# A recurrent layer's state, split into two fp16 parts: the low part as a plain subtraction without a scale

**Trace summary.** How to read it: one execution, slowest core, us unless ns; L and a number is a source line. 1 busy time by engine, 2 the same in 40 slices (tenths; PEclk the granted TensorE clock), 3 DMA queues, 4 the chain that set the end, 5 groups by cost and what they waited for, 6 DMA issues and landing times.

```text
span 1274.1 us, 49061 instructions
## 1 busy us (share of the span) xinstructions
PE 1252.0 (98%) x19692; PEld 1016.2 (80%) x19692; DVE 977.8 (77%) x4775; ACT 570.1 (45%) x2449; POOL 654.0 (51%) x513
## 2 busy tenths in 40 slices
PE   9699999999999999999999999999999999999997
PEld 7588888888888888888888888888888888888875
DVE  7677777787777787777778777778777777877766
ACT  3134444444444444444444444444444444444432
POOL 4644555654555565455465555556545556555410
PEclk9699999999999999999999999999999999999999
DMA  8103322212322321232331232232133223123112
GB/s 167 33 3 68 68 52 68 65 28 63 68 57 64 69 48 39 68 68 52 69 68 25 62 69 56 64 68 50 37 68 68 52 69 68 33 55 68 26 28 51
DMA packets 139939, 73.46 MB, mean 58 GB/s; under 512 B 6976, under 2 KB 138176, under 8 KB 139712
## 3 DMA queue, kind: packets, MB, share of 16 engines
q1 hardware_dynamic: 139136, 70.35, 24.8%
q10 hardware_dynamic: 576, 0.00, 0.0%
HBM read 36.77 MB, written 33.55 MB: 55 GB/s over the span
## 4 chain that ended last, share of the span: by engine, by line
PE 96%; DVE 2%; issue 1%; POOL 1%; DMA 0%; SPq 0%; ACT 0%; POOLq 0%; DVEq 0%
PE mm_ps L643 21%; PE rec_ps L703 19%; PE mm_ps L645 18%; PE mm_ps L644 18%; PE rec_ps L684 17%; PE mm_ps L615 1%; DMA w_raw<-in_L_cond_weight_dram 0%; PE h_ps L634 0%; POOL x L251 0%; DVE x L333 0%; DVE xs L342 0%; POOL xs L239 0%; DVE x_t L421 0%; DVE wh_max L348 0%; DVE w_lo L337 0%
## 5 line engine op out<-in xcount | busy, mean ns | idle before, releaser
L541 ACT ACTIVATE h_parts<-pre 128x64 f16<-128x64 f32 x1024 | 254.9, 249 | 644.0 <-DVE pre L459 644.0
L452 DVE SCALAR_TENSOR_TENSOR pre_hi<-rec_ps,wh_down,xw 128x64 f32<-128x64 f32 x1024 | 243.9, 280 | 198.6 <-PE rec_ps L703 196.1
L684 PEld LDWEIGHTS rec_ps<-h_parts,wh_lo 128*128 128x128 f16 x8192 | 239.6, 96 | 138.9 <-issue 130.9
L703 PE MATMUL rec_ps<-h_parts,wh_hi 128*128 128x64 f16 x8192 | 323.8, 192 | 0.3 <-DVE lo_max L467 0.2
L251 POOL TENSOR_TENSOR x<-zd,x_t 128x512 f32<-128x512 f32 x128 | 164.3, 1283 | 287.5 <-DVE zd L430 280.3
L684 PE MATMUL rec_ps<-h_parts,wh_lo 128*128 128x32 f16 x8192 | 290.9, 177 | 0.8 <-ACT xw L536 0.8
L703 PEld LDWEIGHTS rec_ps<-h_parts,wh_hi 128*128 128x128 f16 x8192 | 271.3, 97 | 2.3 <-DVE lo_max L467 0.3
L467 DVE CUSTOM_DVE_ANT_1 h_parts<-h_ps,h_parts 128x64 f16<-128x64 f32 x1024 | 204.2, 214 | 67.5 <-ACT h_ps L542 56.0
L459 DVE SCALAR_TENSOR_TENSOR pre<-rec_ps,wh_down_lo,pre_hi 128x64 f32<-128x64 f32 x1024 | 239.2, 275 | 0.0
L643 PE MATMUL mm_ps<-x_hi,wx_lo 128*128 128x512 f32 x512 | 223.5, 437 | 10.3 <-DVE wx_lo L400 8.9
L256 POOL TENSOR_TENSOR x_lo<-x,x_hi 128x512 fp32r<-128x512 f32 x124 | 159.7, 1288 | 138.9 <-ACT x_hi L531 138.9
(11 more groups left out here) (64 smaller groups left out, 1126.8 us busy)
## 6 DMA issues: line engine op xcount, KB each, us to landing
x_rows<-in_x_dram SPq DMA_DIRECT2D x128, 256.0 KB, 5.2
out_dram<-y_rows SPq DMA_DIRECT2D x256, 128.0 KB, 3.0
w_raw<-in_L_cond_weight_dram SPq DMA_DIRECT2D x4, 256.0 KB, 4.5
wx_raw<-in_L_cond_Wx_dram SPq DMA_DIRECT2D x4, 256.0 KB, 8.5
wh_raw<-in_L_cond_Wh_dram SPq DMA_DIRECT2D x4, 256.0 KB, 10.6
bias_t<-in_L_cond_b_dram ACTq DMA_DIRECT2D x4, 0.5 KB, 2.0
cond_rows<-in_cond_dram SPq DMA_DIRECT2D x4, 16.0 KB, 1.7
```

The costliest lines, as they stand in the source:

```text
L452: v.scalar_tensor_tensor(out=pre_hi[:, HALVES[half]], in0=rec_ps[half][:, :, 0, 0:B], scalar=wh_down[:], in1=xw[:, par, HALVES[half], s * ...
L541: a.activation(h_parts[:, HALVES[half], 0, :], pre[:, HALVES[half]], ACT.Tanh).then_inc(h_hi_ready[half], 1)
L684: mm(rec_ps[half][:, m % 2, 1, 0:B], wh_lo[:, k, cols(m)], h_parts[:, k, 0, :], start=(m % 2 == 0 and k == 0), stop=False, skip_group_chec ...
L703: last = mm(rec_ps[half][:, m % 2, :, 0:B], wh_hi[:, k, cols(m)], h_parts[:, k, :, :], start=False, stop=(m % 2 == 1 and k == FC - 1), ski ...
```

**Timings so far.**

- median of 3 runs: 1273.86 us (1273.16 to 1276.39)
- profiled execution, its own time: 1276.19 us
- span of that execution: 1274.1 us
- PE busy: 1252.0 us, 98%
- DVE busy: 977.8 us, 77%, 4775 instructions
- ACT busy: 570.1 us, 45%
- POOL busy: 654.0 us, 51%
- PE in the chain that ended last: 96% of the span
- mean granted TensorE clock: 0.989

**Computes.**

```python
x = x + einsum('bsi,io->bso', x * ys[:, None, :], weight) * d[:, None, :]     # ys, d from cond: [32, 512]
xw = einsum('ntd,dh->nth', x, Wx) + b
def step(h_prev, xw_t):
    h_next = tanh(xw_t + h_prev @ Wh)
    return h_next, h_next
_, hs = scan(step, cond, swapaxes(xw, 0, 1))
x = x + swapaxes(hs, 0, 1)
```

**Change tried.** The state's low part becomes a plain subtraction that writes fp16, with no scale and no accumulator output; the wait for the fp32 state no longer signals a semaphore of its own, and stands directly on the subtraction. The constant LO goes from 1024 to 1, so L365 and L373 multiply by 1.

```diff
-LO = 1024.0
+LO = 1.0
@@ h_low
-                dve.wait_ge(h_ready[half], n + 1).then_inc(h_seen[half], 1)
-                v.tensor_tensor_reduce(out=h_parts[:, HALVES[half], 1, :],
-                                       in0=h_ps[:, HALVES[half], s % (2 * GROUP), :],
-                                       in1=h_parts[:, HALVES[half], 0, :], scale=LO, scalar=0.0, op0=ALU.subtract,
-                                       op1=ALU.max, accum_out=lo_max[:, half:half + 1]).then_inc(h_lo_ready[half], 1)
+                dve.wait_ge(h_ready[half], n + 1)
+                v.tensor_tensor(h_parts[:, HALVES[half], 1, :], h_ps[:, HALVES[half], s % (2 * GROUP), :],
+                                h_parts[:, HALVES[half], 0, :], ALU.subtract).then_inc(h_lo_ready[half], 1)
```

**Effect.** New time over old: 0.9966, so close to no change.

The kernel after takes 1272.14 us (median of 13 runs, 1267.8 to 1275.23), beside 1273.94 us for the kernel before (13 runs, 1273.16 to 1279.31). The ratio is 0.9966, with a 95% interval of 0.9955 to 0.9977: 4.3 us faster (0.0034 times 1273.94 us). The two medians alone lie only 1.80 us apart.

What follows compares the result with a forecast made beforehand. The prediction took TensorE to bound the kernel, on 96% of the chain. Gains of 3.5 us in the middle blocks and 1.4 us in the last made 4.9 us off 1273.86 us: 1269.0 us, range 1266.8 to 1272.6 us.

Steps and rivals of the forecast that it cites:

- TensorE sets the time: Whole chain: TensorE is on 96% of it; shortening VectorE's low part gives back only what TensorE waits for that part.
- The sum: Middle blocks 3.5 us plus last block 1.4 us, 4.9 us off 1273.86 us.
- Fourteen steps: Last block: L703 holds the chain 0.57 us against an ordinary 0.47 us; 0.10 us per step gives 1.4 us.
- once per block, after the scaling at step 2: Middle: L703 holds the chain 0.62 us there, about 0.14 us more; thirty-one blocks give 4.3 us, counted as 3.5.
- only when its accumulator is read: After step 2's scaling: second half's low part done 0.71 us after first operation began; estimated 0.4 us after the change.
- The way to the other side: Strongest rival: plain subtraction starts say 0.1 us later, waits stay, last block's fourteen steps each grow by that; 1275.3 us.
- The factor costs nothing: State's scaling by 1 instead of 1024 keeps its instructions and adds no time.

**Why the prediction came out as it did.**

**What was measured.** The change made the kernel 4.3 us faster (ratio 0.9966, interval 0.9955 to 0.9977), where 4.9 us were forecast; its median of 1272.14 us lies near the upper end of the forecast range, 1266.8 to 1272.6 us, and the setup in front of the recurrence, which differs by up to 4.7 us between the profiled executions, blurs a difference of this size. Without the setup, the two traces give a gain of 5.06 us: 3.49 us in the first 31 of the 32 blocks (the middle) and 1.57 us in the last block. The main cause is that the fp32 state's wait no longer is an instruction of its own: with the signal taken off that wait and nothing else changed, accumulator and factor kept, the middle 31 blocks fell from 1166.87 to 1163.23 us and the last block from 41.13 to 39.65 us, where the full change has 1163.38 and 39.56 us.

**TensorE sets the time, and only its waits for the low part can be given back.** Held: ordinary middle steps take 2.344 us on average before and after, and 3.20 of the 3.49 us gained in the middle had been lost in steps longer than that, the late steps.

**The sum: 3.5 us in the middle and 1.4 us in the last block.** Held in size: 3.49 and 1.57 us by the stages of the two traces. For the last block that is in part luck. Fourteen steps were to give 0.10 us each; eight gave 0.08 to 0.09 us and six only 0.02 to 0.03 us. The rest came from one step that had taken 2.53 us, held up by a gap in VectorE's stream, and takes 2.07 us after, and from 0.25 us behind the last step.

**Where the middle waits sit: "once per block, after the scaling at step 2".** Missed. From one step in one block a rule was made. Before, 25 of 495 steps were late, by 0.06 to 0.21 us, at many positions and in 19 of the 31 blocks. What they share is a place in VectorE's stream that comes every 128 instructions, about every 26 us, where VectorE can stand still without a wait, by up to 0.43 us; where it falls in front of or between the two halves of the low part, TensorE can wait. The one step from which the rule was made was such a step. The sum came out by luck: the late steps are nearly as many as the blocks, and their mean wait, 0.13 us, is near the 0.14 us of that one.

**Why the low part was late: "only when its accumulator is read".** Missed as the main cause. In an ordinary step of the last block the low parts were complete 0.70 us after the first fp32 tanh ended; without the accumulator but with the separate wait 0.66 us; with the accumulator but the wait on the operation 0.55 us; after the change 0.55 us (from the tanh's end at 1237.16 to 1237.71). The read is 0.08 us long, but the second half waits for its own tanh anyway, so the first read runs in a pause. The separate wait stood in the path: 0.18 us from the tanh to the operation, against 0.03 us.

The accumulator's read is not free, though. With it gone and the separate wait kept, the time was already 0.997 of before (interval 0.9955 to 0.9984), with 7 late steps in place of 25, and 3.74 of the 5.06 us were there. Either edit alone brings most of the gain, and they don't add up; that both only have to bring the low part inside the same slack is argued, not shown. Nor is it shown how much of the 3.74 us is the read's own time, as taking out 1024 reads also moves the places every 128 instructions to other steps. The Trainium skill, "VectorE: DVE Perf Modes", section "Two Vector instructions with no wait between them", says that an operation which also writes out its accumulator is two instructions. The trace agrees: 1024 operations and 1024 reads before, only the 1024 subtractions after.

**The way to the other side: a subtraction that starts later by 0.1 us with the wait on it.** The opposite happened: it starts 0.15 us earlier (0.03 us after the tanh against 0.18 us).

**The factor costs nothing.** Held as far as it can be seen: with the factor alone changed the ratio was 1.0 (0.9983 to 1.0018), and the middle and the last block took 1166.78 and 41.12 us.

**What stays open.** Why VectorE's places every 128 instructions bring late steps when a separate wait stands in front of the operation, and none in the middle blocks when it doesn't. The number of instructions alone is not it: with the wait in front of the subtraction, with the wait behind it, and with the accumulator kept and the wait on its operation, the kernel has 48037 instructions each time and passes such a place 38 times in the middle blocks, and has 7, no and no late steps; all 7 have such a place in them or in the step before. (The kernel before passes one 46 times, the kernel after 30 times.) The places fit the supply of instructions: the page's instruction packets of one queue fell from 74 to 66 with 1024 instructions fewer and to 58 with 2048 fewer, so one packet is 128 instructions, and in the kernel before a packet starts 0.5 to 1.1 us behind each of the 17 gaps of 0.15 us or more in which VectorE waits for nothing. The Trainium skill, "Runtime: NRT & Kernel Launch", section "Instruction fetch mechanics", tells of blocks of 256 instructions, the crossing of which is mostly hidden. The measurements here say 128, and crossings that showed as up to 0.21 us on TensorE. No run took the supply of instructions by itself.

**What to carry to other kernels.**

On a chain from engine to engine, look at the time from the end of the producer to the start of the consumer before looking at the consumer's own length: a wait that also signals is an instruction of its own, and cost 0.11 us in front of the plain subtraction and 0.15 us in front of the operation with an accumulator, which itself takes 0.23 us. A late step seen once in a trace should be counted over all blocks before it is given a cause. And a small gain is best read by stages, where a setup that varies by almost 5 us can't cover it.

**What the runs showed of the hardware.**

A wait without a signal was carried by the operation behind it, also by the one with an accumulator: 1024 instructions fewer, and 0.03 us from the tanh to the operation. VectorE's stream has gaps of 0.15 to 0.43 us without any wait, 17 in the middle blocks of the kernel before, each 63 or 64 instructions behind a multiple of 128. Two kernels with the same instructions have them in the same places, and the same 25 late steps.
